# The last block's rows mixed straight from their tile, small products moved to one slot of several blocks, and the last second layer taken by halves of its input

## The diff under test

1. The last block's rows are no longer copied into `x1` for the first two batch entries. Four small DMAs in the recurrence lay the matching rows of `cwn` out by token in `ctok`, with zeros for all other tokens, and `mix_last` multiplies `xo` itself by `ctok`. The rest of the second half (`mix_part(bt, 1)`), whose last rows are cleared, moves ahead of it, between slots 11 and 12 of the last block's feed-forward. The transposes of `xo` (`f_TX`) come after `mix(0)`. The second half of the mixed entries 0 and 1 is copied out of PSUM by VectorE instead of ScalarE.
2. The last block's first transposes write bank 2, and don't wait for `EV2a`.
3. `bound_sums` goes to slot 2 of block 18; the six `shift_rows` go to slot 2 of blocks 21 to 26, one each, with a subtraction on VectorE after each.
4. `linear2` of the last entry runs by halves of its input, and the last result is stored in two halves.

```diff
+                if 2 * j == LAST_ROWS + 2:
+                    sp.wait_ge(cwn_ok, 2)
+                    sp.wait_ge(clear_ok, 6)
+                    for b in range(2):
+                        for q in range(2):
+                            sp.dma_start(ctok[q * B + b::2 * B, b, q, :], cwn[last:P, b, 1, :]).then_inc(ld["cw"], 16)
...
-            sp.wait_ge(fs["o"], NBLK)
-            for b in range(2):
-                for q in range(2):
-                    sp.dma_start(x1[last:P, b, 1, q * D:(q + 1) * D],
-                                 xo[q * B + b::2 * B, 1, :]).then_inc(m_x[b], 16)
             store_x1(NBLK - 1, 1)
...
+                if bt == B - 1:
+                    for k in range(K2):
+                        sp.wait_ge(h2[a], 6 * (bt // 2) + 5 + k)
+                        sp.dma_start(out[bt, k * P:(k + 1) * P, :], res[bt][:, k, :]).then_inc(m_out[a], 16)
+                    break
...
             def f_T1(n, hs):
-                if_prev(fs["EV2a"], n)
+                if n < NBLK - 1:
+                    if_prev(fs["EV2a"], n)
...
-                    l = pe.transpose(F[1][:, k * P:(k + 1) * P],
+                    l = pe.transpose(turned_rows(n)[:, k * P:(k + 1) * P],
...
-                    if n == BOUNDS and slot == 11:
-                        bound_sums()
-                    if n == SHIFTS:
-                        for i in SHIFT.get(slot, ()):
-                            shift_rows(i)
+                    if n == BOUNDS + 1 and slot == 2:
+                        bound_sums(setH[1 - b])
+                    if SHIFTS <= n < SHIFTS + 6 and slot == 2:
+                        shift_rows(n - SHIFTS, setH[1 - b])
...
+            def mix_last(bt):
+
+                if bt == 0:
+                    pe.wait_ge(ld["cw"], 16 + 64)
+                    pe.wait_ge(fs["o"], NBLK)
+                for m in range(2):
+                    for q in range(2):
+                        l = mm(Y(bt, m)[:, q * D:(q + 1) * D], xo[:, 1, m * P:(m + 1) * P], ctok[:, bt, q, :])
+                    l.then_inc(cps[bt], 1)
...
                 if slot == 8:
                     mix_part(0, 0)
                     mix_part(1, 0)
+                elif slot == 11:
+                    mix_part(0, 1)
+                    mix_part(1, 1)
...
+            def linear2_last(a, pr, blk):
+
+                n = 2 * (3 * pr + blk)
+                for k in range(K2):
+                    for w in (WH, WL):
+                        if w == WH:
+                            pe.wait_ge(ghi_ok[a], n + 1 + k)
+                        for m in range(2):
+                            mm(Y(a, m)[:, :], w2part[w][:, blk, k, m * P:(m + 1) * P], g16[0][:, a, k, :],
+                               start=(k == 0 and w == WH))
+                    pe.wait_ge(glo_ok[a], n + 1 + k)
+                    for m in range(2):
+                        l = mm(Y(a, m)[:, :], w2part[WH][:, blk, k, m * P:(m + 1) * P], g16[1][:, a, k, :])
+                        if k == 1:
+                            l.then_inc(l2_ps[a], 1)
+
+            mix(0)
             for n in (NBLK - 2, NBLK - 1):
                 for m in range(2):
                     f_TX(n, m, D * (n % 2))
             pe.wait_ge(row_ok, 1)
-            mix(0)
...
+            def shifted(i, bank):
+
+                dve.wait_ge(shift_ps, i + 1)
+                if i:
+                    dve.wait_ge(rows_read, i)
+                dve.tensor_tensor(mrow[:, :], mrow[:, :], bank[0:3, 0:D], ALU.subtract).then_inc(rows_read, 1)
...
+            def copy_mix(bt):
+
+                dve.wait_ge(cps[bt], 2)
+                dve.tensor_scalar(hm[:, bt, 1, :], banks[4 * bt + 1][:, :], bsum[:, 0, 1:2], None,
+                                  ALU.add).then_inc(hm_dve, 1)
+
+            copy_mix(0)
...
+                        else:
+                            copy_mix(1)
                         normalise(0, pr, blk)
```

More of the change, by code:

```diff
@@ L172, in build_program @@
         rcol = cinv_row[:, 0:3 * K2 * P].rearrange("p (l k n) -> p l k n", l=3, k=K2)
+        ctok = cinv_row[:, 3 * K2 * P:3 * K2 * P + 4 * D].rearrange("p (b q n) -> p b q n", b=2, q=2)
         wstage = [x1[:, 2 * i:2 * i + 2, :, :].rearrange("p a k n -> p (a k n)") for i in range(2)]
@@ L210, in build_program, with turned_rows @@
         F = [banks[6], banks[7]]
+        def turned_rows(n):
+            return banks[2] if n == NBLK - 1 else F[1]
         Fh = [b[:, :].bitcast(BF16) for b in F]
@@ L253, in build_program @@
             sem("bnd_ok"), sem("bnd_ps"), sem("bscale_ok"), sem("w2hi_ok"), sem("w2_ok"))
-        rcol_ok, shift_ps, bsum_ok, rows_read = sem("rcol_ok"), sem("shift_ps"), sem("bsum_ok"), sem("rows_read")
+        rcol_ok, shift_ps, bsum_ok, rows_read = (
+            sem("rcol_ok"), sem("shift_ps"), sem("bsum_ok"), sem("rows_read"))
+        clear_ok = sem("clear_ok")
         cn_in, cn_ps, cn_add, cn_pow = (sem("cn_in"), sem("cn_ps"), sem("cn_add"), sem("cn_pow"))
@@ L269, in build_program @@
               ("T1", "sq1", "mx1", "st1", "t1", "q1", "TQ1", "EV1", "mm1", "u", "g", "sq2", "mx2",
-               "st2", "t2", "q2", "TQ2", "EV2d", "EV2a", "mm2", "y", "o", "chain")}
+               "st2", "t2", "q2", "TQ2", "EV2d", "EV2a", "mm2", "y", "o")}
         f_x = [sem(f"x_rows{i}") for i in range(2)]
@@ L277, in build_program @@
         h2 = [sem(f"m_h2_{i}") for i in range(2)]
+        hm_dve = sem("m_hm_dve")
         ghi_ok, glo_ok = ([sem(f"m_{n}{i}") for i in range(2)] for n in ("ghi", "glo"))
@@ L287, in build_program @@
         m_out = [sem(f"m_out{i}") for i in range(2)]
-        BOUNDS, PARTS, SHIFTS, ROWS_AT = 17, 18, 20, 21
+        LAST_ROWS, BOUNDS, PARTS, SHIFTS = 16, 17, 19, 21
+        ROWS_AT = SHIFTS + 6
         block = ctx.enter_context(nc.Block())
@@ L351, in rows @@
                 load_x(2 * j + 2 + par, par)
+            last = P - BLK // 2
             for j in range(NPAIR - 2):
@@ L368, in _ @@
                 load_x1(s, s, 0, m_early[s])
-            last = P - BLK // 2
             store_x1(NBLK - 2, 0)
@@ L391, in _ @@
             for a in range(2):
-                sp.wait_ge(m_out[a], 16 * 4)
+                sp.wait_ge(m_out[a], 16 * (4 + a))
         @block.gpsimd
@@ L570, in f_TQ2 @@
                     pe.wait_ge(fs["u"], 4 * n + 4)
-                    if n == SHIFTS:
-                        pe.wait_ge(rows_read, 1)
                 if h == 4:
@@ L743, in lora_sums, with bound_sums, shift_rows @@
                 mm(F[0][:, 0:2 * NL], ones32[:, :], lsum[:, :], start=True).then_inc(lsum_ps, 1)
-            def bound_sums():
+            def bound_sums(bank):
                 pe.wait_ge(bnd_ok, 1)
-                mm(F[0][:, 0:6], ones32[:, :], bnd[:, :], start=True).then_inc(bnd_ps, 1)
-            def shift_rows(i):
+                mm(bank[:, 0:6], ones32[:, :], bnd[:, :], start=True).then_inc(bnd_ps, 1)
+            def shift_rows(i, bank):
                 if i == 0:
                     pe.wait_ge(rcol_ok, 1)
[L754 to L758, removed]
+                mm(bank[:, 0:D], rcol[:, i // 2, i % 2, :], wm[:, 2 * (i // 2), i % 2, :], start=True).then_inc(shift_ps, 1)
             def weight_sum(layer):
@@ L833, in iteration @@
                             pe.wait_ge(lora_out, 2 * n)
+                        if i == 4 and n == BOUNDS + 1:
+                            pe.wait_ge(bscale_ok, 1)
+                        if i == 4 and SHIFTS <= n < SHIFTS + 6:
+                            pe.wait_ge(rows_read, n - SHIFTS + 1)
                         fill_x(1 - b, i, start=i in (0, 4))
@@ L880, in mix_part @@
                 else:
-                    pe.wait_ge(m_x[xs], 32 * (bt // 4) + (48 if xs < 2 else 32))
+                    pe.wait_ge(m_x[xs], 32 * (bt // 4) + (16 if xs < 2 else 32))
                 for m in range(2):
@@ L886, in mix_part @@
                                start=(q == 0 and k == 0))
-                    if k == 1:
+                    if k == 1 and bt > 1:
                         l.then_inc(cps[a], 1)
+            def mix_last(bt):
[6 more added lines that the diff above has]
+                    l.then_inc(cps[bt], 1)
             def mix(bt):
-                if bt > 1:
+                if bt < 2:
+                    mix_last(bt)
+                else:
                     mix_part(bt, 0)
-                mix_part(bt, 1)
+                    mix_part(bt, 1)
             ffn(NBLK - 1, 0, BLK)
@@ L915, in half @@
                 def half(k):
-                    if blk == 0:
-                        pe.wait_ge(hm_ok[a], 2 * pr + 1 + k)
+                    if blk == 0 and pr == 0 and k == 1:
+                        pe.wait_ge(hm_dve, 1 + a)
+                    elif blk == 0:
+                        pe.wait_ge(hm_ok[a], 2 * pr + k if pr else 1)
                     else:
@@ L963, in linear2 @@
                     l.then_inc(l2_ps[a], 1)
-            pe.wait_ge(fs["o"], NBLK)
+            def linear2_last(a, pr, blk):
```

(59 more changed lines are left out.)

## The program it belongs to

```python
# x: (8, 512, 256); GRU over t, feed-forward of its outputs, residual
for t in range(512):                        # _L0_cond_ref, serial in t
    z = sigmoid([x_t, h] @ Wz + bz); r = sigmoid([x_t, h] @ Wr + br)
    c = tanh([x_t, r * h] @ Wh + bh)
    h_new = (1 - z) * h + z * c             # ys[t]
    h = tanh(h_new @ Wp + bp) if (t + 1) % 4 == 0 and t < 511 else h_new
x = x + bitlinear(gelu(bitlinear(ys, w1, b1)), w2, b2)   # rms norm, int8-like rounding, ternary weights
# _L1_cond_ref: one 256x256 matrix for each batch entry, applied to x[b] seen as (256, 512)
w = weight / 16 * cond[:, None, :];  w = w * rsqrt(sum(w * w, axis=2) + 1e-8)
m = einsum('boi,bil->bol', w, x.reshape(8, 256, 512)).reshape(8, 512, 256)
for blk in range(3):                        # _L1_ffn_ref, W = dequantised weight + low-rank part
    y = layernorm(h @ W[2*blk].T + b[2*blk]) ; h = h + gelu(y) @ W[2*blk+1].T + b[2*blk+1]   # h starts as m
out = x + h
```

## Baseline

| what | before |
|---|---|
| runs, us | 1500.43, 1496.86, 1498.99 (median 1498.99) |
| the profiled execution: its own time / its span, us | 1500.63 / 1498.7 |
| busy in the span: TensorE / VectorE / ScalarE / GpSimd | 92% / 64% / 50% / 18% |
| share of the chain that ended last: TensorE / ScalarE / VectorE / issue | 66% / 15% / 12% / 5% |
| from one store of a block's rows to the next, ordinary blocks, us | 38.3 |
| the same where block 17 lies between (`bound_sums`), us | 39.25 |
| the same where block 20 lies between (`shift_rows`), us | 42.94 |
| last block: transposes begin / `xo` begins / ends, us | 1261.22 / 1275.68 / 1276.16 |
| first `linear1` of the tail begins, us | 1282.19 |
| last `gelu` begins / last residual ends / span ends, us | 1486.87 / 1494.64 / 1498.7 |

### Profiler output for the unedited kernel

How to read it: one execution, slowest core, us unless ns; L and a number is a source line. 1 busy time by engine, 2 the same in 40 slices (tenths; PEclk the granted TensorE clock), 3 DMA queues, 4 the chain that set the end, 5 groups by cost and what they waited for, 6 DMA issues and landing times.

```text
span 1498.7 us, 57769 instructions
## 1 busy us (share of the span) xinstructions
PE 1381.7 (92%) x23206; PEld 1107.4 (74%) x23206; DVE 957.8 (64%) x5253; ACT 756.2 (50%) x3474; POOL 263.3 (18%) x669
## 2 busy tenths in 40 slices
PE   7889999999999999999999999999999987999998
PEld 6777777777777777777777777777777775676774
DVE  5667777776666666666676666666666666445445
ACT  4655555555545555454455445455555554445543
POOL 2111111111111111111111111111111111233233
PEclk9999999999999999999999999999999999999999
DMA  8100000000000000000000000000000002010000
GB/s 262 37 3 13 14 13 13 13 13 14 13 13 13 14 13 13 13 14 13 13 14 14 13 13 14 13 13 14 13 9 17 8 8 63 7 56 29 29 29 29
DMA packets 27143, 34.94 MB, mean 23 GB/s; under 512 B 3315, under 2 KB 22522, under 8 KB 26490
## 3 DMA queue, kind: packets, MB, share of 16 engines
q1 hardware_dynamic: 26722, 31.23, 6.7%
q10 hardware_dynamic: 152, 0.01, 0.0%
HBM read 22.80 MB, written 8.40 MB: 21 GB/s over the span
## 4 chain that ended last, share of the span: by engine, by line
PE 66%; ACT 15%; DVE 12%; issue 5%; POOL 1%; POOLq 0%; DMA 0%; DVEq 0%
PE bank L493 61%; DVE rh_hi L1530 5%; ACT tr L1099 4%; DVE h L1559 2%; PE bank L949 2%; PE bank L575 2%; ACT half_ring L1110 2%; ACT cand_keep L1108 1%; PE bank L608 1%; ACT hp_hi L1113 1%; ACT u_t L1012 1%; ACT q2T L1021 1%; DVE h L1561 1%; DVE yo L1507 1%; ACT hp_half L1116 1%
## 5 line engine op out<-in xcount | busy, mean ns | idle before, releaser
L493 PEld LDWEIGHTS bank<-h,wpart 128*128 128x128 f16 x7104 | 263.7, 105 | 112.9 <-DVE h L1559 108.8
L493 PE MATMUL bank<-h,wpart 128*128 128x8 f16 x7104 | 326.1, 169 | 8.5 <-DVE h L1559 6.9
L493 PE MATMUL bank<-x_blk,wx 128*128 128x128 f32 (+2 forms) x792 | 276.9, 457 | 0.3 <-DVE bpart L1237 0.3
L493 PE MATMUL bank<-rh_hi,wpart 128*128 128x8 f16 x4064 | 190.3, 170 | 81.6 <-DVE rh_hi L1530 81.6
L493 PEld LDWEIGHTS bank<-rh_hi,wpart 128*128 128x128 f16 x4064 | 147.3, 105 | 138.7 <-DVE rh_hi L1530 134.4
L493 PE MATMUL bank<-h_lo,wpart 128*128 128x8 f16 x3552 | 230.2, 171 | 0.1
L1110 ACT ACTIVATE half_ring<-h 128x16 f32<-128x16 f32 x512 | 111.2, 217 | 213.8 <-DVE h L1561 213.8
L1108 ACT ACTIVATE cand_keep<-bank 128x16 f32<-128x16 f32 x512 | 95.2, 186 | 215.4 <-PE bank L493 215.1
L493 PEld LDWEIGHTS bank<-x_blk,wx 128*128 128x128 f32 x792 | 200.6, 315 | 1.3 <-DVE bpart L1237 0.4
L1559 DVE TENSOR_TENSOR_SCAN h<-zero_z,cand_keep 128x32 f16<-128x32 f32 x508 | 114.0, 224 | 110.6 <-ACT cand_keep L1108 92.2
L493 PEld LDWEIGHTS bank<-h_lo,wpart 128*128 128x128 f16 x3552 | 163.9, 106 | 4.3
(11 more groups left out here) (230 smaller groups left out, 2433.6 us busy)
## 6 DMA issues: line engine op xcount, KB each, us to landing
x_blk<-in_xB SPq DMA_DIRECT2D x32, 128.0 KB, 2.2
xt<-in_xrows SPq DMA_DIRECT2D x32, 128.0 KB, 2.1
mixed<-xo SPq DMA_DIRECT2D x32, 128.0 KB, 1.7
out<-result SPq DMA_DIRECT2D x8, 512.0 KB, 3.1
x<-mixed SPq DMA_DIRECT2D x12, 256.0 KB, 3.9
wh<-in_Wh SPq DMA_DIRECT2D x4, 256.0 KB, 3.6
x<-in_w1P SPq DMA_DIRECT2D x1, 1024.0 KB, 7.2
x<-in_w2P SPq DMA_DIRECT2D x1, 1024.0 KB, 9.1
```

The lines of the kernel that those rows point to most:

```text
L493: return pe.matmul(o, l, r, start=start, stop=True, skip_group_check=True)
```

## Forecast, written ahead of the run

The prediction took each of three places to be bounded by a serial chain with TensorE waiting or late. Recurrence 0.2 us, hand-over about 0.5 us and end 3.0 us gave 3.7 us won: 1495.3 us, 80% range 1492.3 to 1498.8.

## Timing with the edit

Change in run time: -0.32%.

The changed kernel took 1493.97 us (median of 8 runs, 1493.64 to 1494.59) against 1498.53 us before (8 runs, 1496.86 to 1500.43). The ratio is 0.9968, with a 95% interval from 0.9957 to 0.9979: 4.6 us, or 0.3%, faster.

A forecast was written before the change was run, and what follows sets the result against it.

The forecast's parts named there:

- three places: Recurrence, hand-over and end: 0.2 us, about 0.5 us and 3.0 us won, each bounded by a serial chain.
- The first half's matmuls run before the clock falls, 2.3 us for the order: End: last product near 1491 instead of 1493.85, less 0.7 us for both residuals in a row; about 2.3 us won.
- 0.7 us for the half-sized store: End: the last store is half as large, which wins 0.7 us.
- Six shift products in slot 2 of six blocks win nothing over five slots of one block: Recurrence: six products cost about 4.6 us in block 20 and 4.9 us in slot 2, so nothing is won.
- The bound product's move: Recurrence: the bound product, whose block costs 0.95 us, should lose about half of that in its new slot.
- The hand-over wins 0.5 us: Hand-over: DMA wait gone, mixing at full clock and earlier transposes, against added matmuls and VectorE's copy; about 0.5 us won.
- 2.6 us for the DMA's wait: Hand-over: the DMA of the last rows and its wait leave the chain, 2.6 us won.
- 1.7 us for the clock: Hand-over: mixing behind the DMA, 3.56 us at the half clock, should run in 1.9 us at the full one.
- 0.45 us for the earlier transposes: Hand-over: the earlier transposes bring 0.45 us.
- 3.4 us for the sixteen added products: Hand-over: sixteen more mixing matmuls ahead of the second layer's transposes delay `xo` by about 3.4 us.
- 0.5 us for VectorE's copy: Hand-over: VectorE's copy of entry 1 stands ahead of the normalisation and costs another 0.5 us.
- The mixing behind the DMA ran at the half clock, so the full one is a gain of the change: Hand-over: mixing takes 3.56 us at the half clock behind the DMA; without the DMA, 1.9 us at the full one.

## Looking back

### Why the prediction was right, and where its terms were off

The forecast was 1495.3 us, 3.7 us won, in three places; measured were 1493.97 us and 4.6 us.

**The main cause is the end.** TensorE no longer waits for both halves of the last second layer's input, so the granted clock doesn't fall to 0.50 under its twelve products, and the last store is half as large. With this part put back alone the kernel took 0.9984 of the time before, with this part made alone also 0.9984, where the whole change gives 0.9968: half of the gain, about 2.4 us (1.0 to 3.8 us by the interval with this part made alone). In the traces it is 2.42 us up to the last residual and 0.7 us in the store, 3.1 us. The other half is not pinned down: 0.6 us are the moved bound product and 0.5 us the last block's earlier transposes; what the rest is, the runs don't settle. Whether the clock falls in the old hand-over, and the spread of the kernel before, bear on it.

- *The first half's matmuls run before the clock falls, 2.3 us for the order:* right in size, 2.42 us, and the clock did not fall under the second half either. Its own terms, a last product 2.85 us earlier less 0.7 us for two residuals in a row, give 2.15 us; measured were 2.87 us and 0.45 us. It was mostly a matter of the clock: with useless products in the gap and the old order, the twelve products took 2.76 us instead of 4.45 us, and 1.67 us of the 2.42 us were there; the order as such was worth 0.75 us. The Trainium skill, "TensorE: Matmul & The Clock Gate", says in its section "What's actually happening" that the gate goes by how busy the array was recently and passes either half or all of the clock. The traces agree: 0.50 or 1.00 but for windows in which it changed.
- *0.7 us for the half-sized store:* right. With one store in the changed kernel the last stretch was 3.20 us against 2.49 us.
- *Six shift products in slot 2 of six blocks win nothing over five slots of one block:* right. A block with one there takes 0.72 us more (39.03 us against 38.31 us), where 0.8 us was expected, and all blocks concerned took 311.25 us against 311.35 us. (Six times 0.8 us are 4.8 us, not the 4.9 us of the forecast.) The bound product's move won 0.6 us where 0.5 us was expected.
- *The hand-over wins 0.5 us:* the weakest part. Its terms were 2.6 us for the DMA's wait, 1.7 us for the clock and 0.45 us for the earlier transposes, less 3.4 us for the sixteen added products and 0.5 us for VectorE's copy. They add up to about 0.8 us, not 0.5 us; and at five or six products a microsecond, the rate it names, sixteen take 2.7 to 3.2 us, not 3.4 us. The added products were mis-sized: they delayed `xo` by 2.55 us, and in a kernel that leaves them out (and with them part of the mixed rows) the first `linear1` came 2.65 us earlier. The earlier transposes brought 0.5 us, and VectorE's copy cost 0.54 us, as said. One cost was left out: the transposes of `xo`, moved behind its mixing, hold back the first `linear1` by 0.44 us. The profiled pair shows 1.0 us won in all (1.58 us, less 0.54 us in the tail). That the sum came out near is partly luck, as the errors offset each other.
- *The mixing behind the DMA ran at the half clock, so the full one is a gain of the change:* this step failed as a rule. It held in the profiled pair, and again with the end changed alone (3.38 us at 0.50). But with the old hand-over put back into the changed kernel the clock stayed at 1.00 in the profile, the mixing took 1.97 us with the DMA's wait ahead of it, and the kernel took 0.9969 of the time before, against 0.9968 with the new hand-over. What the new hand-over is worth thus depends on whether the clock falls in the old one: 1.0 us lost against the profile in which it didn't. Why it fell in two profiles and not in the third, whose transposes came 0.5 us earlier, stays open. It may differ between executions of one kernel: the mean granted clock of the kernel before was 0.997 in 15 of 38 runs, 0.998 in 12 and 0.999 in two, with medians of 1501.6, 1500.2 and 1498.4 us, and in the other nine it can't be read. The Trainium skill, "TensorE: Matmul & The Clock Gate", section "What's actually happening", says that the gate's timing runs freely and doesn't start with the kernel, so that the same work can meet it at another point; no run here shows that by itself.

The profiled pair overstates the gain by 1.4 us. Some 0.8 us of that may lie behind the last residual, where the kernel before needed 4.06 us and kernels with the same single store 3.20 and 3.27 us.

### What to carry to other kernels

At a place where TensorE waits for another engine, look at the granted clock of the work behind the wait, not only at the wait: starting on the half of the input that is ready can be worth more by the clock it keeps than by the time it overlaps. Work that is moved off a critical wait has to go where the engine is idle; sixteen products put in front of the chain's next step gave back 2.6 us of what the missing DMA had won. And a clock seen at half speed in one profile, or in two, is not yet a property of the order of work: a third profile of the same hand-over showed full speed, so look at the mean clock of every execution before pricing a fall.

### What the runs showed of the hardware

- An idle stretch of 2.47 us of TensorE was followed by a clock of 0.50 in the profiles of both kernels with the old end, from 0.8 and 0.3 us after the restart on (by the 0.62 and 0.56 of the window in which it fell); a stretch of 1.28 us at the same place, or 0.31 us behind ten useless products, was not. In the hand-over, 1.9 us of idleness were followed by 0.50 in two profiles and by 1.00 in one.
- Products of 128x128 by 128x256 in fp32 go at different rates at a granted clock of 1.00: 1.0 us for a product of two records among the recurrence's small matmuls (857.71 to 858.70), 0.47 us in the tail (eight records in 1.89 us), and the early mixing in between, 4.85 to 5.56 us for sixteen records in four profiles. Why was not tried.
- The last stretch of the span needed 4.06 us (one store) and 3.42 us (two) in the two kernels with the recurrence and hand-over of before, and 0.8 to 0.9 us less in the others with the same stores (3.20 and 3.27 us; 2.49 to 2.59 us). In the two slow ones the last 0.5 to 0.75 us of the transfer moved 8 to 25 GB/s, after 350 to 410 GB/s. Each is one profile; why was not tried.
